# Graph attention: transposing the input on VectorE, and the output projection one slot later

## What was changed

x is loaded a second time, four graphs at a time, in four DMAs that each put a quarter of the channels on 32 partitions. VectorE transposes 32x32 blocks of it into xt in SBUF, in place of TensorE's three transposes into PSUM. ScalarE copies xt_hi from there ahead of ctx_hi instead of behind the last Q/K chunk, and GpSimd makes xt_lo instead of VectorE. The rows of Wq, Wk and Wv are loaded in the order that fits the transposed channels. The projection of a graph runs one slot later, between the transposes of the probabilities and Q/K chunk 0, and VectorE's residual stands behind pt_lo instead of at the slot's start. All slots are written out; the loop and its register waits are gone.

```diff
-FIRST, LAST = -5, GRAPHS + 2
+FIRST, LAST = -8, GRAPHS + 2
...
-def slots(engine, slot, near, turns=()):
...
-    with engine.Fori(LOOP_FROM, LOOP_TO, RING) as base:
...
+SLOTS = tuple(Slot(n) for n in range(FIRST, LAST))
...
+        x_quad = sb("x_quad", [128, 2, LOAD * QUADS, CH * SIDE])
+        xt = sb("xt", [128, 2, CH * TOK])
...
+                for quad in range(QUADS):
+                    part, rows = slice(SIDE * quad, SIDE * (quad + 1)), slice(96 * quad, 96 * (quad + 1))
+                    sp.dma_start(stage[w][part], W[rows].rearrange("(c j) n -> j c n", j=SIDE)).then_inc(w_loaded[w], 16)
...
+            def load_quads(group):
+                if group >= 2:
+                    sp.wait_ge(xt_done, LOAD * (group - 1))
+                four = x[LOAD * group:LOAD * (group + 1)].rearrange("g (f i) c -> i (g f) c", i=SIDE)
+                for quad in range(QUADS):
+                    sp.dma_start(x_quad[SIDE * quad:SIDE * (quad + 1), group % 2],
+                                 four[:, :, 96 * quad:96 * (quad + 1)]).then_inc(quads_loaded[group % 2], 16)
...
+                if s.has(4):
+                    cols = slice(s.half(0) * TOK, (s.half(0) + 1) * TOK)
+                    pool.wait_ge(xt_hi_done, s.at(5))
+                    hi = xt_hi[:, s.parity(0), :, cols].bitcast(F32)
+                    nc.gpsimd.tensor_tensor(xt_lo[:, s.parity(0), :, cols],
+                                            xt[:, s.half(0), :].rearrange("p (c t) -> p c t", c=CH), hi,
+                                            ALU.subtract).then_inc(xt_lo_done, 1)
...
                 if s.has(0):
                     exps(s, 1)
+                if s.has(4):
+                    act.wait_ge(xt_done, s.at(5))
+                    if s.after(0):
+                        act.wait_ge(v_done, s.at(1))
+                    nc.scalar.copy(xt_hi[:, s.parity(0), :, s.half(0) * TOK:(s.half(0) + 1) * TOK],
+                                   xt[:, s.half(0), :].rearrange("p (c t) -> p c t", c=CH)).then_inc(xt_hi_done, 1)
                 if s.has(-1):
                     act.wait_ge(ctx_done, s.at(0))
...
                 if s.qk():
                     qk_hi(s, 2)
-                if s.has(4):
-                    act.wait_ge(xt_done, s.at(5))
-                    nc.scalar.copy(xt_hi[:, s.parity(0), :, s.half(0) * TOK:(s.half(0) + 1) * TOK],
-                                   a_ps[:, 0:HID].rearrange("p (c t) -> p c t", c=CH)).then_inc(xt_hi_done, 1)
...
-                if s.has(4):
-                    dve.wait_ge(xt_hi_done, s.at(5))
...
-                                            ALU.subtract).then_inc(xt_lo_done, 1)
+                if s.has(5):
+                    four, g = divmod(s.n + 5, LOAD)
+                    dve.wait_ge(quads_loaded[four % 2], 64 * (four // 2) + 64)
+                    if s.after(-3):
+                        dve.wait_ge(xt_lo_done, s.at(4))
+                    nc.vector.transpose(xt[:, s.half(1), :], x_quad[:, four % 2, QUADS * g:QUADS * (g + 1), :].rearrange(
+                        "p f (c j) -> p c f j", c=CH)).then_inc(xt_done, 1)
...
             def projection(s):
-                pe.wait_ge(ctx_lo_done, s.at(0))
-                if s.after(2):
-                    pe.wait_ge(resid_done, s.at(-1))
+                pe.wait_ge(ctx_lo_done, s.at(-1))
+                if s.after(3):
+                    pe.wait_ge(resid_done, s.at(-2))
...
                 if s.has(-1):
                     transposed_probs(s)
+                if s.has(-2):
+                    projection(s)
                 if s.qk():
                     qk_products(s, 0)
                     qk_products(s, 1)
                 if s.has(-1):
                     context(s)
                 if s.qk():
                     qk_products(s, 2)
-                if s.has(4):
-                    transposed_x(s)
                 if s.has(1):
                     values(s)
-                if s.has(-1):
-                    projection(s)
```

More of the change, by code:

```diff
@@ L26 @@
 GROUP = 2
+QUADS, SIDE = 4, 32
+LOAD = 4
 RING = 4
@@ L30, with __init__ @@
 FLOAT_MAX = 3.4028234663852886e38
-FIRST, LAST = -5, GRAPHS + 2
-LOOP_FROM, LOOP_TO = RING, GRAPHS - 2 * RING
+FIRST, LAST = -8, GRAPHS + 2
 QK_CHUNKS = ((("q", 0), ("k", 0), ("q", 1)), (("k", 1), ("q", 2), ("k", 2)))
 class Slot:
-    def __init__(self, n, j, near, turns):
-        self.n, self.j, self.near, self.turns = n, j, near, turns
+    def __init__(self, n):
+        self.n, self.j = n, n % RING
     def at(self, d):
-        return self.n + d if self.near is None else self.near[self.j + d]
+        return self.n + d
     def turn(self, d, ring):
-        if self.turns is None:
-            return 16 * ((self.n + d) // ring) + 16
-        return self.turns[ring, (self.j + d) // ring]
+        return 16 * ((self.n + d) // ring) + 16
     def has(self, d):
-        return self.near is not None or 0 <= self.n + d < GRAPHS
+        return 0 <= self.n + d < GRAPHS
     def after(self, d):
-        return self.near is not None or self.n >= d
+        return self.n >= d
     def qk(self):
-        return self.near is not None or -2 <= self.n < GRAPHS - 2
+        return -2 <= self.n < GRAPHS - 2
     def half(self, d):
@@ L71, in parity @@
         return (self.j + d) % 4 // 2
-def slots(engine, slot, near, turns=()):
-    for n in range(FIRST, LOOP_FROM):
-        slot(Slot(n, n % RING, None, None))
-    with engine.Fori(LOOP_FROM, LOOP_TO, RING) as base:
[L80 to L92, removed]
+SLOTS = tuple(Slot(n) for n in range(FIRST, LAST))
 def build(nc, x, adj, Wq, bq, Wk, bk, Wv, bv, Wf, bf, out):
@@ L168, in build @@
         x_loaded = [sem(f"x_loaded{j}") for j in range(RING)]
+        quads_loaded = [sem(f"quads_loaded{j}") for j in range(2)]
         adj_loaded = [sem(f"adj_loaded{j}") for j in range(RING)]
@@ L199, in _ @@
             for w, W in (("q", Wq), ("k", Wk), ("v", Wv), ("f", Wf)):
-                sp.dma_start(stage[w][:], W.rearrange("(c p) n -> p c n", p=128)).then_inc(w_loaded[w], 16)
+                if w == "f":
+                    sp.dma_start(stage[w][:], W.rearrange("(c p) n -> p c n", p=128)).then_inc(w_loaded[w], 64)
+                    continue
+                for quad in range(QUADS):
+                    part, rows = slice(SIDE * quad, SIDE * (quad + 1)), slice(96 * quad, 96 * (quad + 1))
+                    sp.dma_start(stage[w][part], W[rows].rearrange("(c j) n -> j c n", j=SIDE)).then_inc(w_loaded[w], 16)
             for w, b in (("q", bq), ("k", bk), ("v", bv)):
@@ L204, in _ @@
             sp.dma_start(bf_row[:], bf.rearrange("(a n) -> a n", a=1).partition_broadcast(128)).then_inc(biases_loaded, 16)
+            def load_quads(group):
[5 more added lines that the diff above has]
+                                 four[:, :, 96 * quad:96 * (quad + 1)]).then_inc(quads_loaded[group % 2], 16)
             def slot(s):
+                if (s.n + 8) % LOAD == 0 and s.has(8):
+                    load_quads((s.n + 8) // LOAD)
                 if s.has(5):
@@ L209, in slot @@
                     if s.after(-1):
-                        long_met(sp, s, x_loaded[jx], 16)
-                        sp.wait_ge(xt_done, s.at(2))
                         sp.wait_ge(x_bf_done, s.at(2))
@@ L215, in slot @@
                     if s.after(0):
-                        long_met(sp, s, adj_loaded[s.j], 16)
                         sp.wait_ge(edges_done, s.at(1))
@@ L219, in slot @@
                 if s.has(-2):
-                    long_met(sp, s, stored[s.half(0)], 16)
                     sp.wait_ge(normed_done, s.at(-1))
                     sp.dma_start(out[s.at(-2)], normed[:, s.half(0), :]).then_inc(stored[s.half(0)], 16)
-            slots(sp, slot, near=range(-2, 9))
+            for s in SLOTS:
+                slot(s)
             for j in range(2):
@@ L246, in slot @@
                     ja = (s.j + 1) % RING
-                    long_met(pool, s, adj_loaded[ja], 16)
                     pool.wait_ge(adj_loaded[ja], s.turn(1, RING))
@@ L254, in slot @@
                     h = s.half(0)
-                    long_met(pool, s, mean_done, 1)
                     pool.wait_ge(mean_done, s.at(-1))
@@ L266, in slot @@
                     nc.gpsimd.tensor_tensor(p, p, r, ALU.mult).then_inc(probs_done, 1)
-            slots(pool, slot, near=range(-1, 6), turns=((RING, 0), (RING, 1)))
+            for s in SLOTS:
+                slot(s)
         @block.scalar
@@ L276, in _ @@
                 else:
-                    act.wait_ge(w_loaded[w], 16)
+                    act.wait_ge(w_loaded[w], 64)
                 nc.scalar.copy(w_hi[w][:], stage[w][:]).then_inc(w_hi_made, 1)
@@ L336, in slot @@
                     nc.scalar.copy(v_hi[:, s.half(1), :], b_ps[:, 0:HID]).then_inc(v_hi_done, 1)
-            slots(act, slot, near=range(0, 9))
+            for s in SLOTS:
+                slot(s)
         @block.vector
@@ L348, in _ @@
             last.then_inc(keys_zeroed, 1)
```

(24 more changed lines are left out.)

## What the kernel has to compute

```python
q = _heads(x @ Wq + bq); k = _heads(x @ Wk + bk); v = _heads(x @ Wv + bv)
scores = jnp.einsum('bhqd,bhkd->bhqk', q, k) / np.sqrt(HEAD_SIZE)
bias = jnp.where(graph_mask, 0.0, NEG)[:, None]
probs = jax.nn.softmax(scores + bias, axis=-1)
ctx = jnp.einsum('bhqk,bhkd->bhqd', probs, v)
ctx = ctx.transpose(0, 2, 1, 3).reshape(B, S, H)
out = _layernorm(x + (ctx @ Wf + bf))
```

## The kernel as it stood

| what | value |
|---|---|
| median time of 3 runs | 1294.64 us (1294.15 to 1295.05) |
| span of the profiled execution | 1292.6 us |
| busy: TensorE (PE) / VectorE (DVE) / ScalarE (ACT) / GpSimd (POOL) | 1254.1 / 1076.8 / 913.9 / 457.0 us |
| granted TensorE clock, in tenths, in nearly all slices | 9 |
| three transposes of x on TensorE, L537, all graphs | 63.7 us busy |
| weight loads that begin the projection, L464: idle before them | 49.6 us, behind ctx_lo of VectorE |
| start of x_bf in two neighbouring slots | 599.08 and 608.62 us |

### Its profile

One profiled execution on the slowest core, in us unless ns is written; L12 is line 12 of the kernel. 1 busy time (PEld: TensorE's weight loads), 2 busy tenths in 40 slices (PEclk: granted clock), 3 DMA queues, 4 the chain that ended last, 5 costly groups with the idle time before them and its releaser, 6 DMA issues.

```text
span 1292.6 us, 29893 instructions
## 1 busy us (share of the span) xinstructions
PE 1254.1 (97%) x9222; PEld 1208.3 (93%) x9222; DVE 1076.8 (83%) x3539; ACT 913.9 (71%) x2885; POOL 457.0 (35%) x647
## 2 busy tenths in 40 slices
PE   4999999999999999999999999999999999999995
PEld 3999999999999999999999999999999999999994
DVE  5788888888888888888888888888888888888885
ACT  3777677677677777777767767767767777776773
POOL 1233333333333333333333333333333333333332
PEclk9999999999999999999999999999999999999998
DMA  4011111111111111111111111111111111111100
GB/s 125 21 39 46 44 38 42 47 38 38 51 38 38 51 38 38 51 38 38 50 39 38 46 43 38 44 45 38 42 47 38 38 51 38 38 47 42 39 26 25
DMA packets 58258, 55.24 MB, mean 43 GB/s; under 512 B 23808, under 2 KB 58240, under 8 KB 58240
## 3 DMA queue, kind: packets, MB, share of 16 engines
q1 hardware_dynamic: 58240, 55.01, 14.2%
HBM read 29.82 MB, written 25.17 MB: 43 GB/s over the span
## 4 chain that ended last, share of the span: by engine, by line
PE 77%; ACT 14%; DVE 7%; issue 1%; DMA 1%; SPq 0%; POOL 0%; POOLq 0%; ACTq 0%; DVEq 0%
PE o_ps L464 8%; PE pc_ps L489 6%; PE b_ps L466 6%; PE b_ps L465 6%; PE b_ps L464 6%; DVE ctx_lo L437 6%; PE o_ps L466 5%; PE o_ps L465 5%; ACT ctx_hi L324 5%; ACT k_hi L302 5%; ACT probs L286 4%; PE a_ps L464 4%; PE sc_ps L465 4%; PE a_ps L466 4%; PE sc_ps L466 4%; PE sc_ps L464 4%
## 5 line engine op out<-in xcount | busy, mean ns | idle before, releaser
L312 ACT CAST pt_hi<-pc_ps 128x512 fp32r<-128x512 f32 (+1 forms) x256 | 110.1, 483 | 308.9 <-PE pc_ps L489 308.9
L286 ACT ACTIVATE probs<-neg_scores,neg_max 128x128 f32<-128x128 f32 x768 | 302.4, 396 | 7.6 <-DVE neg_max L368 1.0
L266 POOL TENSOR_TENSOR probs<-probs,prob_inv 128x768 f32<-128x768 f32 x128 | 188.4, 1472 | 322.2 <-DVE prob_inv L442 322.2
L368 DVE CUSTOM_DVE_ANT_0 neg_scores<-sc_ps,edge_bias 128x128 f32<-128x128 f32 x768 | 172.5, 287 | 17.0 <-PE sc_ps L466 15.0
L244 POOL TENSOR_TENSOR x_bf<-x_in,out_bias 128x384 f32<-128x384 f32 x128 | 128.7, 1006 | 143.2 <-DVE resid L398 125.7
L437 DVE TENSOR_TENSOR ctx_lo<-pc_ps,ctx_hi 64x384 fp32r<-64x384 f32 x256 | 141.7, 553 | 26.6 <-ACT ctx_hi L324 24.9
L464 PE MATMUL o_ps<-wf_hi,ctx_hi 128*128 128x384 f32 x384 | 143.6, 374 | 9.1 <-DVE ctx_lo L437 5.2
L257 POOL TENSOR_SCALAR var_eps<-mean_var 128x1 f32<-128x1 f32 x128 | 28.4, 222 | 345.2 <-DVE mean_var L424 345.2
L286 ACT ACTIVATION_READ_ACCUMULATOR probs<-neg_scores,neg_max 128x1 f32 x768 | 145.2, 189 | 0.0
L464 PE MATMUL b_ps<-wv_hi,xt_hi 128*128 128x384 f32 x384 | 140.9, 367 | 0.7 <-DVE k_lo L385 0.7
L413 DVE TENSOR_TENSOR pt_lo<-pc_ps,pt_hi 128x512 fp32r<-128x512 f32 (+1 forms) x256 | 130.9, 553 | 0.5 <-ACT pt_hi L312 0.5
(11 more groups left out here) (101 smaller groups left out, 4103.9 us busy)
## 6 DMA issues: line engine op xcount, KB each, us to landing
x_in<-in_x_dram SPq DMA_DIRECT2D x128, 192.0 KB, 2.4
out_dram<-normed SPq DMA_DIRECT2D x128, 192.0 KB, 1.9
adj_in<-in_adj_dram SPq DMA_DIRECT2D x128, 16.0 KB, 2.0
stage_q<-in_L_gnn_Wq_dram SPq DMA_DIRECT2D x1, 576.0 KB, 4.0
stage_k<-in_L_gnn_Wk_dram SPq DMA_DIRECT2D x1, 576.0 KB, 5.1
stage_v<-in_L_gnn_Wv_dram SPq DMA_DIRECT2D x1, 576.0 KB, 6.3
stage_f<-in_L_gnn_Wf_dram SPq DMA_DIRECT2D x1, 576.0 KB, 7.3
bf_row<-in_L_gnn_bf_dram SPq DMA_DIRECT2D x1, 192.0 KB, 7.2
```

Of the source, the lines that this page charges most:

```text
L266: nc.gpsimd.tensor_tensor(p, p, r, ALU.mult).then_inc(probs_done, 1)
L286: last = nc.scalar.activation(probs[:, s.half(0), cols], neg_scores[:, cols], ACT.Exp, scale=-1.0, bias=neg_max[:, s.half(0), h:h + 1], ac ...
L312: nc.scalar.copy(pt_hi[:, cols], pc_ps[:, cols]).then_inc(pt_hi_done[part], 1)
L368: last = nc.vector.tensor_tensor_reduce(out=neg_scores[:, cols], in0=sc_ps[:, cols], in1=edge_bias[:, s.half(0), :], scale=-1.0, scalar=FL ...
```

## On the chip

Change in run time: +16.1%.

The changed kernel takes 1504.68 us (median of 4 runs, 1496.56 to 1509.68) against 1294.66 us of the kernel before: 1.161 times as long, 95% interval 1.1581 to 1.1639. The profiled execution has a span of 1507.9 us against 1292.6, so 215.3 us more.

The account below looks back on a forecast made before the run. TensorE, 97% busy, was taken to bound the kernel before; after the change a lengthened once-a-slot loop would. 1.3 us mean over 128 slots, 166 us, on 1294.6 gave 1461 us, range 1400 to 1505 (8 in 10).

Parts of the forecast that it names:

- the sum: Whole kernel: 1.3 us a slot as the mean growth, over 128 slots 166 us, added to 1294.6 us, giving 1461 us.
- The loop and what enters it: From one slot's probability transposes to the next's: projection 1.66 us and xt_hi 0.47 us enter, so the slot grows 1.2 us.
- a slack of some 0.9: Between normalization's end and the next slot's transposes: 1.02 us, some 0.1 of it hand-over, leaving 0.9 us.
- The second lock: In every other slot the last K chunk, made behind ctx_hi, also holds up the next scores: 1.4 us estimated there.
- The gain of 0.5 us a slot on TensorE: On TensorE, removing x's transposes and the wait before the projection would alone bring a slot to about 9.0 us.
- the two gains named: On TensorE: three transposes of x removed, about 0.33 us a slot, and the projection's weights no longer 0.38 us late.
- the other side named there: Exponentials and ctx_hi not held by chunk 1, TensorE sets 9.0 us a slot, near 1222 us; chance of faster 0.06.
- The period of 9.54 us: Whole kernel before the change: graphs follow each other 9.54 us apart, with TensorE busy 97% of the span.
- VectorE's and GpSimd's new work: VectorE swaps one 128x384 pass for another; GpSimd, 35% busy, has room for xt_lo before the normalization.

## Looking back

### Why the prediction was right

The main cause of the 210 us is the order of work, not the transposes: the projection ahead of the Q/K chunks and xt_hi ahead of ctx_hi stand in a loop that closes once a slot, from the transposes of the probabilities through chunk 1, ctx_hi, ctx_lo, the reciprocal and the normalization to the next slot's transposes. With both put back (and GpSimd's xt_lo behind the normalization again), and all the rest of the change left in, the kernel took 1294.6 us against 1296.1 before. The forecast of 1461 us, with 1400 to 1505, named this loop. That 1504.68 us lies just inside the range is luck: two of the four runs lie above it, and the sum had no term for what filled the gap.

- **The loop and what enters it: right.** The forecast put the projection, 1.66 us, and xt_hi, 0.47, against a slack of some 0.9, and so let the slot grow by 1.2 us. In the trace the projection takes 1.65 us of the loop and xt_hi keeps ctx_hi back 0.53, and the transposes start 0.06 us after the normalization ends, where 1.02 us lay before. The slots that wait for the normalization grew from 9.75 us (the mean before) to 10.77, 1.0 us.
- **The second lock: right, and too small.** In every other slot the next scores wait for the last K chunk, 1.4 us by an estimate for which the forecast shows no working; those slots grew from 9.75 to 11.46, 1.7 us. The two kinds together gave 1.37 us a slot where 1.3 was forecast: the first error and this one go opposite ways.
- **What was missing: TensorE's clock.** The sum held the matmuls at full clock. In 28 of 61 of the slots with the scores' wait (1.92 us on average) the granted clock fell to about half soon after that wait (in one of them 0.52 over 3.2 us, from 1.3 us after it), and the slot took 13.05 us instead of 11.46: 44.5 us in the profiled execution, which took 1509.68 us; without them it would be some 1465, near the 1461 of the sum. With xt_hi and xt_lo alone put back the same wait is 1.37 us, no steady slot shows the fall, and the kernel takes 1407.9 us. Why some of the equal waits bring the fall and others do not stays open. The Trainium skill, in "TensorE: Matmul & The Clock Gate", Part 1, says that the throttled clock is the default and activity releases it; the trace agrees in kind, the clock being lower after a wait and full again within the slot.
- **The gain of 0.5 us a slot on TensorE, to about 9.0 us: wrong.** "TensorE bounds the kernel" was read from 97% busy (and the two gains named, 0.33 and 0.38 us off 9.54, would give 8.8). With both moves undone TensorE has the x transposes less and the slot goes from 9.75 to 9.72 us only, because the projection's wait for ctx_lo, at its weight loads, grows from 49.6 to 64.9 us. The old order already had a loop (transposes, chunk 1, ctx_hi, ctx_lo, projection, scores) as long as the slot. The wait for ctx_lo was its sign. This did not touch the forecast, since the longer loop decides, but it makes the other side named there, 1222 us, unreachable by the transposes alone.
- **The period of 9.54 us: off.** It came from two neighbouring starts of x_bf, whose distance alternates between about 9.6 and 9.9 us; over a hundred slots the period is 9.75 us. Only differences went into the sum.
- **VectorE's and GpSimd's new work: right that it is no main cause, wrong that xt_lo has room before the normalization.** The block transpose on VectorE takes 0.573 us where the subtraction it replaces took 0.553. But xt_lo, where the change puts it, meets VectorE's output scaling in every other slot, and the scaling takes 1.17 us instead of 0.48. With the projection alone put back, that made those slots 0.67 us longer, some 41 us in all. In the changed kernel the last K chunk hides most of it: it costs at most 0.16 us in every other slot.

The parts, measured apart: the projection later, put into the kernel before, costs 108 us; xt_hi ahead of ctx_hi together with xt_lo ahead of the normalization, with the projection in its old place, costs 64 us, of which the traces give some 24 to xt_hi and 41 to the meeting of xt_lo with the scaling. In the changed kernel they cost 210 together. They do not simply add: the clock falls, 44.5 us of the profiled execution, appear only there, and the meeting of xt_lo with the scaling costs less there. No run separated xt_hi's place from xt_lo's in the changed kernel.

### What to carry to other kernels

Before moving a piece of work to hide its wait, close the loop: follow the chain from an instruction to its own next turn, through every engine's fixed order, and compare its length with the period; work put ahead of a loop's link costs nearly its full duration once the slack (here 0.9 us) is used up: xt_hi, 0.50 us long, cost 0.4. A short wait of the busiest engine at the same place in every period can be the sign that a loop is already as long as the period, as it was here (49.6 us in 127 waits); then taking other work off that engine returns as longer waiting (64.9 us). And where TensorE comes to wait in every period, its clock can fall too, so the loss can be larger than the waits: it fell here with waits of 1.9 us, not with waits of 1.4.

### What the runs showed of the hardware

- **The clock fell with waits of about 1.9 us**, in 28 of 61 such slots and not in the others, though the work and the waits (1.91 to 1.96 us) are the same. The changed kernel's time spreads with it: its four runs took 1509.68, 1505.77, 1503.59 and 1496.56 us at a mean granted clock of 0.961, 0.965, 0.965 and 0.971, where the kernel with xt_hi and xt_lo put back gave 1407.77 and 1407.96 at 0.992.
- **VectorE and GpSimd can hold each other up.** In the changed kernel the output scaling takes 1.17 us in the slots where it meets GpSimd's xt_lo, and 0.48 in the others, in these rows of its timeline (the last is from the slot after):

```profile
700.02 1.02 POOL L255 TENSOR_TENSOR xt_lo<-xt,xt_hi 128x384 fp32r<-128x384 f32 x1
```

```profile
700.09 1.17 DVE L425 TENSOR_SCALAR normed<-resid,mean_var,rstd 128x384 f32<-128x384 f32 x1 [0.48 <-POOL rstd L249]
701.17 1.11 DVE L431 TENSOR_TENSOR ctx_lo<-pc_ps,ctx_hi 64x384 fp32r<-64x384 f32 x2
...
711.35 0.48 DVE L425 TENSOR_SCALAR normed<-resid,mean_var,rstd 128x384 f32<-128x384 f32 x1
```

Over all graphs its mean is 0.806 us against 0.480 before and 0.480 with xt_hi and xt_lo put back. ctx_lo stands right behind it, though ctx_hi had been done since 700.49. The Trainium skill, in "SBUF — State Buffer", section "SBUF: two separate sides", says that VectorE in its two-port modes and GpSimd share a pair of ports and one blocks the other; the trace agrees, the scaling, begun 0.07 us after xt_lo, ending 0.22 us after it; that the scaling runs in such a mode no trace here shows. In that slot the last K chunk's high part is ready at 702.38 and its low part starts at 702.54, so the collision costs at most 0.16 us of this loop. With the projection put back alone nothing hides it, and the slots that hold it are 0.67 us longer than with xt_lo behind the normalization. No run took it away alone.
